# Graph convolution with residual and layer norm: bias written into PSUM by ScalarE, straight-line code, normalisation on GpSimd

## The edit

The loop and its rings give way to straight-line code. One buffer with a place for each group holds x, then the residual sum, then the output, so no load waits for a buffer and loads run eight groups ahead. In groups 2 to 15 ScalarE writes the biases into PSUM and the matmuls add to what stands there; groups 0 and 1 keep the bias matmuls, in group 0 behind the products. ScalarE also makes the mask and the test in one pass, with the slope 1024 in place of GpSimd's copy. GpSimd normalises all graphs of groups 0 to 13, ScalarE those of group 14, VectorE those of group 15. The scaled variance and the shift move from GpSimd to VectorE. The loads at the start are ordered anew.

```diff
-RING = 4
-ROUNDS = GROUPS // RING
-WARM_UP = 12
-WARM_STEP = 3
-ACT_NORM = 3
-ACT_NORM_END = (4, 4, 1, 0)
-DVE_MOMENTS = 2
-STORE_LAG = 7
+LAST = GROUPS - 1
+AHEAD = 8
+MASKS = 4
+VALS = 3
+WARM_UP = 16
+FILLED = 2
+STEEP = 1024.0
+NORM_POOL = {LAST - 1: (), LAST: ()}
+NORM_ACT = {LAST - 1: (0, 1, 2, 3), LAST: ()}
+NORM_DVE = {LAST: (0, 1, 2, 3)}
...
-        x_sb = sb("x_sb", [128, RING, GB, D], F32)
-        adj_sb = sb("adj_sb", [128, RING, GB, N], I32)
-        mask = sb("mask", [128, RING, GB, N], F32)
-        xT_hi = sb("xT_hi", [128, RING, GB * N], F32R)
-        xT_lo = sb("xT_lo", [128, RING, GB * N], F32R)
+        rows = sb("rows", [128, GROUPS, GB, D], F32)
+        adj_sb = sb("adj_sb", [128, GROUPS, GB, N], I32)
+        mask = sb("mask", [128, MASKS, GB, N], F32)
+        xT_hi = sb("xT_hi", [128, 2, GB * N], F32R)
+        xT_lo = sb("xT_lo", [128, 2, GB * N], F32R)
...
-        o_sb = sb("o_sb", [128, RING, GB, D], F32)
...
+        def parts(g):
+            return (range(0, GB // 2), range(GB // 2, GB)) if g == LAST else (range(GB),)
+        def upto(g, i=None):
+            return sum(len(parts(j)) for j in range(g)) + (len(parts(g)) if i is None else i + 1)
...
+            sp.dma_start(w_nat[:, 0, :], w_loop).then_inc(w_in, 16)
+            def load_x(g):
+                sp.dma_start(rows[:, g, :, :], x_g[g]).then_inc(x_in[g], 16)
+            def load_adj(g):
+                sp.dma_start(adj_sb[:, g, :, :], adj_g[g]).then_inc(adj_in[g], 16)
+            def store(g, graphs):
+                sp.dma_start(out_g[g, :, span(graphs), :], rows[:, g, span(graphs), :]).then_inc(stored, 16)
+            load_x(0)
+            for g in range(1, AHEAD):
+                load_x(g)
+                load_adj(g - 1)
+            for g in range(LAST):
+                if norm_pool(g):
+                    sp.wait_ge(o_pool, through(norm_pool, g))
+                if norm_act(g):
+                    sp.wait_ge(o_act, through(norm_act, g))
+                if norm_dve(g):
+                    sp.wait_ge(o_dve, through(norm_dve, g))
+                store(g, range(GB))
+                if g + AHEAD <= GROUPS:
+                    load_adj(g + AHEAD - 1)
+                if g + AHEAD < GROUPS:
+                    load_x(g + AHEAD)
+            sp.wait_ge(o_dve, through(norm_dve, LAST) + 1)
+            store(LAST, parts(LAST)[1])
...
+            def make_rstd(g):
+                for i, graphs in enumerate(parts(g)):
+                    pool.wait_ge(var_ready, upto(g, i))
+                    pool.tensor_tensor(rstd[:, g, span(graphs)], var_eps[:, g, span(graphs)],
                                        minus_half[:, span(graphs)], ALU.pow).then_inc(rstd_ready, 1)
...
+            def normalise(g):
+                if norm_pool(g):
+                    pool.wait_ge(shift_ready, g + 1)
+                    for b in norm_pool(g):
+                        ts = pool.tensor_scalar(rows[:, g, b, :], rows[:, g, b, :], rstd[:, g, b:b + 1],
+                                                shift[:, g, b:b + 1], ALU.mult, ALU.add)
+                    ts.then_inc(o_pool, 1)
+            for g in range(GROUPS):
+                if g >= 1:
+                    normalise(g - 1)
+                make_rstd(g)
...
+            def add_bias(g, start):
+                for b in range(0, GB, 2):
+                    mm = pe.matmul(hg_ps[g % 2][:, b:b + 2, :, :].rearrange("p b a d -> p b (a d)"), shares[:, :],
+                                   bias_rows[:, :, :].broadcast_to([128, 2, 2 * D]), start=start, stop=True,
+                                   skip_group_check=True)
+                return mm
...
+            def project_hi(g, graphs, clear=False):
+                for b in graphs:
+                    for i, w in enumerate((wcat_hi, wcat_lo)):
+                        pe.matmul(hg_ps[g % 2][:, b, :, :], xT_hi[:, g % 2, b * N:(b + 1) * N], w[:, :, :],
+                                  start=clear and b % 2 == 0 and i == 0, stop=True, skip_group_check=True)
...
+            pe.wait_ge(wg_in, 16)
+            pe.transpose(sum_ps[1][:, 0, :], wg_nat[:, 0, :], ident[:, :]).then_inc(wgT_done, 1)
+            pe.wait_ge(w_in, 16)
+            pe.transpose(sum_ps[0][:, 0, :], w_nat[:, 0, :], ident[:, :]).then_inc(wT_done, 1)
+            pe.wait_ge(wgT_copied, 1)
+            pe.matmul(hg_ps[1][:, 0, 0, :], w_nat[:, 0, :], wgT[:, 0, :], start=True, stop=True)\
                 .then_inc(wprod_done, 1)
+            transpose_x(0)
+            pe.wait_ge(wlo_ready, 2)
+            pe.wait_ge(hi_ready, 1)
+            project_hi(0, range(GB), clear=True)
+            pe.wait_ge(lo_ready, 1)
+            project_lo(0, range(GB))
+            pe.wait_ge(bias_step, 2)
+            add_bias(0, start=False).then_inc(hg_done, 1)
+            transpose_x(1)
+            for s in range(2, GROUPS + 2):
+                p = s - 1
+                if p < GROUPS:
+                    if p >= 2:
+                        pe.wait_ge(vals_ready, upto(p - 2))
+                    if p < FILLED:
+                        add_bias(p, start=True)
+                    else:
+                        pe.wait_ge(bias_filled, p - FILLED + 1)
+                    pe.wait_ge(hi_ready, p + 1)
+                    project_hi(p, range(0, 2))
+                    pe.wait_ge(lo_ready, p + 1)
+                    mm = project_lo(p, range(0, 2))
+                    if p == LAST:
+                        mm.then_inc(hg_done, 1)
+                if s < GROUPS:
+                    transpose_x(s)
+                if p < LAST:
+                    project(p, range(2, 3))
+                aggregate(s - 2)
+                if p < LAST:
+                    project(p, range(3, 4)).then_inc(hg_done, 1)
+                if p == LAST:
+                    project(p, range(2, 4)).then_inc(hg_done, 1)
...
+            act.dma_start(wg_nat[:, 0, :], wg_loop).then_inc(wg_in, 16)
...
-            def test(group):
-                k, rnd = group
-                wait(act, adj_in, group, 16)
-                act.activation(excess[:, k, :, :], adj_sb[:, k, :, :].bitcast(U32), ACT.Relu, bias=-1.0,
-                               accum_out=row_excess[:, bass.ds(rnd * RING + k, 1)]).then_inc(adj_tested[k], 1)
...
+            def make_mask(g):
+                act.wait_ge(adj_in[g], 16)
+                if g >= MASKS:
+                    act.wait_ge(sums_done, upto(g - MASKS))
+                act.activation(mask[:, g % MASKS, :, :], adj_sb[:, g, :, :].bitcast(U32), ACT.Relu,
+                               bias=1.0 - STEEP, scale=STEEP,
+                               accum_out=row_steep[:, g:g + 1]).then_inc(mask_ready, 1)
+            def normalise(g):
+                if norm_act(g):
+                    act.wait_ge(shift_ready, g + 1)
+                    for b in norm_act(g):
+                        a = act.activation(rows[:, g, b, :], rows[:, g, b, :], ACT.Identity,
+                                           bias=shift[:, g, b:b + 1], scale=rstd[:, g, b:b + 1])
+                    a.then_inc(o_act, 1)
+            def fill_bias(g):
+                act.wait_ge(vals_ready, upto(g - 2))
+                act.activation(hg_ps[g % 2][:, :, :, :].rearrange("p b a d -> p b (a d)"),
+                               bias_f[:, :, :].rearrange("p a d -> p (a d)").unsqueeze(1)
+                               .broadcast_to([128, GB, 2 * D]), ACT.Copy).then_inc(bias_filled, 1)
+            for s in range(GROUPS + 4):
+                if s < GROUPS:
+                    copy_hi(s)
+                if FILLED <= s < GROUPS:
+                    fill_bias(s)
+                if s >= 4:
+                    normalise(s - 4)
+                if 1 <= s <= GROUPS:
+                    make_gate(s - 1)
+                if s < GROUPS:
+                    make_mask(s)
+            act.wait_ge(o_dve, through(norm_dve, LAST))
+            act.dma_start(out_g[LAST, :, 0:GB // 2, :], rows[:, LAST, 0:GB // 2, :]).then_inc(stored, 16)
...
+            for s in range(GROUPS):
+                copy_lo(s)
+                if s >= 2:
+                    make_y(s - 2, 0)
+                if s >= 3:
+                    make_shift(s - 3)
+                if s >= 1:
+                    make_vals(s - 1, 0)
+                if s >= 2:
+                    measure(s - 2, 0)
+                    scale_var(s - 2, 0)
+            make_shift(LAST - 2)
+            make_vals(LAST, 0)
+            make_y(LAST - 1, 0)
+            measure(LAST - 1, 0)
+            scale_var(LAST - 1, 0)
+            make_vals(LAST, 1)
+            make_y(LAST, 0)
+            measure(LAST, 0)
+            scale_var(LAST, 0)
+            make_shift(LAST - 1)
+            make_y(LAST, 1)
+            measure(LAST, 1)
+            scale_var(LAST, 1)
+            normalise(LAST, 0)
+            normalise(LAST, 1)
```

(129 more changed lines are left out.)

277 lines of the change are left out of this document (45 added, 232 removed).

## The computation

```python
def _direction(x, W, Wg, b, bg, adj, rel_ids):
    h = x @ W.T
    g = h @ Wg.T
    vals = (h[:, :, None, :] + b) * jax.nn.sigmoid(g[:, :, None, :] + bg)
    onehot = (adj[..., None] == rel_ids).astype(h.dtype)
    return jnp.einsum('bnmr,bmrd->bnd', onehot, vals)
...
rels = jnp.arange(2, NUM_REL + 1)   # 39 relations
out = _direction(node, W_fwd, Wg_fwd, b_fwd, bg_fwd, adj_mat, rels)
out = out + _direction(node, W_bwd, Wg_bwd, b_bwd, bg_bwd, adj_t, rels)
out = out + _direction(node, W_loop, Wg_loop, b_loop, bg_loop, adj_t, rel1)
return jax.nn.relu(out)
...
x = _layernorm(x + _L0_gnn_ref(...), axis=-1)   # eps 1e-5
```

## The kernel as it stood

| What | Value |
| --- | --- |
| time, median of 3 runs | 70.96 us (69.51 to 71.48) |
| profiled execution, span | 67.5 us |
| TensorE busy | 56.5 us, 84% |
| VectorE busy | 49.8 us, 74% |
| ScalarE busy | 47.6 us, 71% |
| GpSimd busy | 36.7 us, 54% |
| chain that ended last | PE 72%, DVE 10%, DMA 9%, issue 3% |
| 40 to 50 us, busy in 10 us | PE 10.00, DVE 8.95, ACT 9.09, POOL 6.79, granted clock 1.00 |
| mean of one, ACT | copy of the high part 596 ns, test 620 ns, its accumulator read 190 ns, normalising one graph 483 ns |
| mean of one, DVE | low part 690 ns, residual 671 ns, statistics of two graphs 421 ns |
| DMA | 12.90 MB, mean 191 GB/s |

### Its profile

The page is one execution under the profiler, slowest core; times in us unless marked ns, Lnnn a source line. Parts: engine busy times, 40 slices in busy tenths (PEclk is TensorE's granted clock), DMA queues, the critical chain, the costliest instruction groups (busy, mean ns, idle before and its releaser), DMA issues.

```text
span 67.5 us, 1626 instructions
## 1 busy us (share of the span) xinstructions
PE 56.5 (84%) x433; PEld 53.4 (79%) x433; DVE 49.8 (74%) x113; ACT 47.6 (71%) x112; POOL 36.7 (54%) x86
## 2 busy tenths in 40 slices
PE   0976599999999999999999999999999999920020
PEld 0954599999999999999899999999999999810000
DVE  0007325688778898989798989898989898998920
ACT  0623077473789898989898989898998989976000
POOL 5000573307675848585949393759494853649400
PEclk9999999999999999999999999999999999999655
DMA  0779998009182639698879798969688905073780
GB/s 0 200 212 308 294 288 237 15 22 288 57 264 84 199 107 260 196 276 222 243 197 273 230 268 221 292 190 298 204 246 239 273 8 157 13 203 96 218 246 0
DMA packets 25941, 12.90 MB, mean 191 GB/s; under 512 B 848, under 2 KB 25936, under 8 KB 25936
## 3 DMA queue, kind: packets, MB, share of 16 engines
q1 hardware_dynamic: 24848, 12.32, 64.7%
q10 hardware_dynamic: 1088, 0.52, 2.8%
HBM read 8.65 MB, written 4.19 MB: 190 GB/s over the span
## 4 chain that ended last, share of the span: by engine, by line
PE 72%; DVE 10%; DMA 9%; issue 3%; SPq 1%; ACT 1%; DVEq 0%; ACTq 0%
PE hg_ps L444 21%; PE sum_ps L463 18%; PE xT_ps L422 11%; PE hg_ps L449 11%; PE hg_ps L437 10%; DMA x_sb<-in_x 9%; DVE o_sb L686 3%; DVE stats L674 3%; DVE y L665 2%; ACT gate L572 1%; DVE vals L655 1%; SPq L290 1%; SPq L289 1%; PE xT_ps L513 1%; DVE var_eps L272 0%
## 5 line engine op out<-in xcount | busy, mean ns | idle before, releaser
L582 ACT ACTIVATE o_sb<-y,shift,rstd 128x128 f32<-128x128 f32 x45 | 20.0, 483 | 0.9 <-POOL shift L379 0.9
L444 PE MATMUL hg_ps<-wcat_hi,xT_hi 128*128 128x256 f32 x64 | 19.6, 318 | 0.0
L374 POOL TENSOR_TENSOR rstd<-var_eps,minus_half 128x4 f32<-128x4 f32 (+1 forms) x17 | 16.6, 979 | 2.0 <-DVE neg_mean L276 0.8
L444 PE MATMUL hg_ps<-wcat_lo,xT_hi 128*128 128x256 f32 x64 | 17.3, 281 | 0.0
L463 PE MATMUL sum_ps<-vals,mask 128*128 128x128 f32 x124 | 16.5, 275 | 0.1
L463 PEld LDWEIGHTS sum_ps<-vals,mask 128*128 128x128 f32 x124 | 15.2, 191 | 0.3 <-issue 0.3
L449 PE MATMUL hg_ps<-wcat_hi,xT_lo 128*128 128x256 f32 x64 | 15.2, 281 | 0.0
L655 DVE TENSOR_TENSOR vals<-hg_ps,gate 128x512 f32<-128x512 f32 (+1 forms) x17 | 11.1, 659 | 4.5 <-ACT gate L572 4.5
L572 ACT ACTIVATE gate<-hg_ps 128x512 f32<-128x512 f32 (+1 forms) x17 | 9.7, 574 | 6.2 <-PE hg_ps L449 6.2
L646 DVE TENSOR_TENSOR xT_lo<-xT_ps,xT_hi 128x512 fp32r<-128x512 f32 x16 | 11.0, 690 | 3.8 <-ACT xT_hi L564 3.7
L444 PEld LDWEIGHTS hg_ps<-wcat_lo,xT_hi 128*128 128x128 f32 x64 | 12.2, 190 | 0.7
(11 more groups left out here) (38 smaller groups left out, 35.3 us busy)
## 6 DMA issues: line engine op xcount, KB each, us to landing
adj_sb<-in_adj SPq DMA_DIRECT2D x16, 256.0 KB, 3.7
x_sb<-in_x SPq DMA_DIRECT2D x15, 256.0 KB, 3.3
out<-o_sb SPq DMA_DIRECT2D x15, 256.0 KB, 3.1
x_sb<-in_x ACTq DMA_DIRECT2D x1, 256.0 KB, 3.6
out<-o_sb ACTq DMA_DIRECT2D x1, 128.0 KB, 2.2
out<-o_sb SPq DMA_DIRECT2D x1, 128.0 KB, 1.9
w_nat<-in_L_gnn_W_loop SPq DMA_DIRECT2D x1, 64.0 KB, 2.7
wg_nat<-in_L_gnn_Wg_loop SPq DMA_DIRECT2D x1, 64.0 KB, 3.5
```

The lines of the kernel that those rows point to most:

```text
L374: pool.tensor_tensor(rstd[:, k, span(graphs)], var_eps[:, k, span(graphs)], minus_half[:, span(graphs)], ALU.pow).then_inc(rstd_ready, 1)
L444: pe.matmul(hg_ps[k % 2][:, b, :, :], xT_hi[:, k, b * N:(b + 1) * N], w[:, :, :], start=False, stop=True, skip_group_check=True)
L582: a = act.activation(o_sb[:, k, b, :], y[:, k, b, :], ACT.Identity, bias=shift[:, k, b:b + 1], scale=rstd[:, k, b:b + 1])
```

## Timing with the edit

The edit cost 1.0% of the run time.

| | before | after |
| --- | --- | --- |
| time, median of 4 runs | 70.23 us | 70.24 us (69.91 to 70.42) |
| profiled execution, span | 67.5 us | 68.6 us |

The ratio of after to before is 1.0105, with a 95% interval from 1.0054 to 1.0156: one per cent slower. It compares undisturbed runs alone, and two of the four of before were disturbed, so it lies above the ratio of the medians. The prediction was 65.7 us, from 63.0 to 68.6.

The account below looks back on a forecast made before the run. TensorE was taken to set the pace at 3.22 us a group, and four close engines to allow 2.95 us after the change. Savings of 3.8, 0.9 and 0.5 us sum to 5.2 us, giving 65.7 us, range 63.0 to 68.6.

Parts of the forecast that it names:

- 3.8 us from the middle: Groups 0 to 13's steady stretch: 14 groups, each 0.27 us shorter at 2.95 us a group, save 3.8 us.
- 0.9 us from the start: Start: the first projection begins without waiting for the second input, saving 0.9 us.
- 0.5 us from the tail: Tail: VectorE has three normalisations fewer to do, saving 0.5 us.
- the first projection no longer waits for the second input: Start: that wait held TensorE back 1.35 us until 7.51 us; removing it was to save 0.9 us.
- TensorE's own 2.76 us a group: Middle: without the 0.47 us pair of bias matmuls in 14 of 16 groups, TensorE needs about 2.76 us a group.
- ScalarE's own 2.65 us: Middle: fill 1.04 us with copy, gate, test and accumulator read is 3.05 us, less overlaps 2.65 us a group.
- four engines so close, coupled by two PSUM buffers, I put at 2.95 us: Middle: TensorE 2.76, ScalarE 2.65, VectorE 2.85, GpSimd 2.65 us together give a 2.95 us group, saving 3.8 us.
- 1.25 us was put down for its four normalisations: Middle, GpSimd: some 1.25 us for four normalisations plus 1.01 us of power, looped with VectorE's shift, about 2.65 us.
- VectorE loses three normalisations: 0.5 us: Tail: VectorE's three normalisations fewer were to shorten it by 0.5 us.
- The strongest way to the other side: Middle: fill, mask and GpSimd loop stall one another, a group takes 3.3 us, time about 70.8 us; slower given 0.05.

## Review

### Why the prediction was wrong

The prediction (65.7 us) was a sum: 3.8 us from the middle, 0.9 us from the start, 0.5 us from the tail. Measured in the profiled executions, the middle gave 1.90 us, the start took 1.36 us, the tail 1.24 us and the last stores 0.40 us; the kernel came out 1% slower (ratio 1.0105).

**The main cause: what the middle won, the two ends gave back, because the new straight-line order puts work there behind other work.** At the start the second group's transposes stand on TensorE behind the whole first projection. Putting that one order back, alone, brought the first neighbour sums from 13.21 to 11.81 us (11.85 us before) and the kernel to 68.88 us (ratio to before 0.989, where the change had 1.0105). In the tail half of the last projection stands behind sums that wait, the last products stand behind a shift that waits 1.12 us for GpSimd's power, and GpSimd normalises group 13 there, which ScalarE did before. Putting these three back, together and with nothing else, shortened the tail from 11.11 to 9.98 us (9.87 us before) and brought the kernel to 69.25 us (ratio 0.994); how much each of them gave stays open.

**The start, the step that failed:** "the first projection no longer waits for the second input", hence 0.9 us. It did begin earlier, at 8.11 us against 8.47 us, 0.36 us and not 0.9 us: the first group's own transposes came at 6.42 us against 5.13 us, and TensorE then waited 0.78 us for their copy. But what was taken out of its way was put behind it, and the second group's copy, second projection and first sums hang on that. The prediction followed one instruction and not the next one in the queue.

**The middle, right in its kind and wrong in size:** TensorE's own 2.76 us a group was right: with the last graph projected before the sums, the fill left out and half of GpSimd's normalisations left out, the period was 2.76 to 2.79 us and TensorE had no gap. ScalarE's own 2.65 us was right too (8.47 us busy of 10 us, 2.64 us a group). The step "four engines so close, coupled by two PSUM buffers, I put at 2.95 us" was mis-sized, 3.8 us against 1.90 us. It added up the work of each engine and put a small surcharge on it. What sets the period is rings of waits: each runs over several engines, from an instruction to the same instruction of the next group, and none of the engines need be full. The longest, 3.12 us, ran from the sums over the last graph's projection, the gate and the product to the next sums. With the last graph projected before the sums, alone, the period was 3.04 us and the kernel took 69.38 us (ratio 0.996). Behind it stood projection, transposes, copy and fill, 3.04 us; with the fill left out as well it was 3.01 us, which GpSimd's ring of shift, normalisations and power set. In the kernel before TensorE had no gap at 3.25 us a group on average; the order that makes the first ring stood there already, and the other two came with the change, one through the fill and one through GpSimd's normalisations. So the change took out 0.47 us of TensorE's work and met the first ring after about 0.13 us.

**GpSimd, mis-sized and yet not the cause:** 1.25 us was put down for its four normalisations; they took 1.75 us (453 ns each by the mean), and its ring 3.01 us where 2.65 us was expected. But with half of the normalisations left out, alone, the period stayed at 3.12 us: its ring would have come to count only behind the two longer ones.

**The tail:** "VectorE loses three normalisations: 0.5 us" looked at VectorE's load, and the tail took 1.24 us more. The order of the queues, the waits in them and GpSimd's extra group account for 1.13 us of that.

**The strongest way to the other side** was told as stalls among the fill, the mask and GpSimd that make a group 3.3 us. A group took 3.12 us; the time came out there (70.24 us) for another reason, the two ends.

What stays open: no run puts start, tail and middle right together, so that the gains add up is argued from the stretches, not shown. And the last stores' 0.40 us were not tried.

### What to carry to other kernels

When an operation leaves the busiest engine, don't add up the engines' work: walk each ring of waits once round, from an instruction to the same instruction of the next group, through every queue on its way, and the longest ring is the new period. In an in-order queue an instruction that needn't wait stands behind one that does, so the order at the start and the end, where nothing hides a wait, has to be checked by itself. And taking work off an engine that looks nearly full shows whether it counts: half of GpSimd's normalisations away, and the period stayed at 3.12 us.

### What the runs showed of the hardware that was not expected

VectorE's scaled variance, four columns wide, often took twice its time while GpSimd normalised. By tile, with the shortest, median and longest ns, in the changed kernel and with half of GpSimd's normalisations:

```profile
L577 DVE TENSOR_SCALAR var_eps<-stats x17: 169/334/386, 16.7 to 63.1; 128x4 f32<-128x4 f32 x15, 128x2 f32<-128x2 f32 x2
```

```profile
L577 DVE TENSOR_SCALAR var_eps<-stats x17: 169/170/171, 16.4 to 62.6; 128x4 f32<-128x4 f32 x15, 128x2 f32<-128x2 f32 x2
```

The median is 334 ns against 170 ns. In the changed kernel one of 0.38 us began at 41.64 us and ended at 42.02 us, and GpSimd's normalisations had run from 40.25 to 42.00 us. The Trainium skill, SBUF — State Buffer, section "Who interferes with whom", says that such a VectorE operation can use a pair of ports that it shares with GpSimd, and that whoever comes first holds it for the whole instruction; the trace agrees. Not every one was held: one at 44.77 us took 0.17 us, though GpSimd normalised from 43.42 to 45.18 us. With half of the normalisations the period was the same 3.12 us, so the middle did not pay for it.

The same normalisation on GpSimd took 794 ns when it subtracted the mean, read from the statistics, and then multiplied, against 453 ns when it multiplied and then added the shift. Whether the operations or the place of the scalars makes the difference was not tried.

In the run with the last graph projected before the sums, the fill left out and half of GpSimd's normalisations left out, TensorE's granted clock fell in the start. Length of the stretch, then busy time (instructions) of PE, PEld, DVE, ACT and POOL, the granted clock, DMA share and GB/s:

```profile
8.60:12.50 3.90, 3.90 (x19) 3.40 (x17) 0.11 (x1) 0.94 (x3) 0.12 (x1) 0.56 1.18 289
```

Before it, TensorE had waited 0.41 us for the first input and 0.78 us for its copy, with 2.16 us busy of the 3.60 us up to 8.60 us. From 8.60 to 12.50 us the mean granted clock was 0.56, between its levels of 1.2 and 2.4 GHz and near the lower, and the first sums began at 15.15 us against 13.42 us in the run that differs only by GpSimd's normalisations. In the changed kernel the same stretch had a clock of 1.00. So about 1.7 us of that run's span of 65.6 us come from the clock, and its middle alone is read above.
